# Making half of an FFN chunk on VectorE, from PSUM, instead of on ScalarE

## What was changed

ScalarE makes the tanh alone. VectorE makes half from the same PSUM slot with one operation (times 0.5, plus the bias column), right ahead of the gate and behind the wait for the tanh; a new semaphore, `h_half`, is raised by it, and the gate waits for that semaphore. TensorE's hidden product, which waited for the tanh of the chunk two before, now waits for its half, since that is the slot's last reader.

```diff
+        h_half = sig("h_half", FC)
...
-                pe.wait_ge(h_tanh.sem, h_tanh.upto(f, c - 2))
+                pe.wait_ge(h_half.sem, h_half.upto(f, c - 2))
                 product(hidden[:, c % 2, 0:STEP],
...
             def tanh_chunk(f, c):
                 act.wait_ge(h_ready.sem, h_ready.upto(f, c))
                 act.wait_ge(h_gate.sem, h_gate.upto(f, c - 2))
-                act.activation(half[:, c % 2, :], hidden[:, c % 2, 0:STEP], ACT.Identity,
-                               bias=col[:, C_B1 + c:C_B1 + c + 1], scale=0.5)
                 act.activation(tanh[:, c % 2, :], hidden[:, c % 2, 0:STEP], ACT.Tanh,
                                bias=col[:, C_B1 + c:C_B1 + c + 1], scale=0.5).then_inc(h_tanh.sem, 1)
...
             def gate_chunk(f, c):
                 dve.wait_ge(h_tanh.sem, h_tanh.upto(f, c))
+                dve.tensor_scalar(half[:, c % 2, :], hidden[:, c % 2, 0:STEP], 0.5, col[:, C_B1 + c:C_B1 + c + 1],
+                                  ALU.mult, ALU.add).then_inc(h_half.sem, 1)
+                dve.wait_ge(h_half.sem, h_half.upto(f, c))
                 dve.wait_ge(h_rounded.sem, h_rounded.upto(f, c - 2))
                 dve.wait_ge(h_left.sem, h_left.upto(f, c - 2))
                 dve.scalar_tensor_tensor(out=gate[:, c % 2, :], in0=tanh[:, c % 2, :], scalar=1.0,
```

More of the change, by code:

```diff
@@ L629, in _ @@
             for s in (xT_left, q_dve, v_copied, s_biased, s_peak, s_shifted, c_share, c_scaled,
-                      c_left, o_added, x1_scaled, x1_done, x1T_left, h_gate, h_left, y_added, z_scaled,
+                      c_left, o_added, x1_scaled, x1_done, x1T_left, h_half, h_gate, h_left, y_added, z_scaled,
                       z_done, z_stats, z_moments):
```

## What the kernel has to compute

```python
x = _rmsnorm(x + attn_out, alpha1, gamma1)
ff = jax.nn.silu(x @ w1 + b1) @ w2 + b2
x = _rmsnorm(x + ff, alpha2, gamma2)
```

## Where the time went without the edit

| what | value |
|---|---|
| median of 3 executions | 2756.17 us (2751.11 to 2759.13) |
| profiled execution, its own time | 2748.04 us |
| profiled execution, span of the core | 2745.8 us |
| mean granted TensorE clock, share of full speed | 0.978 |
| TensorE matmul (PE) busy | 2419.9 us, 88% |
| VectorE (DVE) busy | 1802.2 us, 66% |
| ScalarE (ACT) busy | 1307.3 us, 48% |
| GpSimd (POOL) busy | 919.5 us, 33% |

### Profiler output for the unedited kernel

One profiled execution on the slowest core, in us unless ns is written; L12 is line 12 of the kernel. 1 busy time (PEld: TensorE's weight loads), 2 busy tenths in 40 slices (PEclk: granted clock), 3 DMA queues, 4 the chain that ended last, 5 costly groups with the idle time before them and its releaser, 6 DMA issues. The chain is left out here.

```text
span 2745.8 us, 59849 instructions
## 1 busy us (share of the span) xinstructions
PE 2419.9 (88%) x19520; PEld 2311.8 (84%) x19520; DVE 1802.2 (66%) x4035; ACT 1307.3 (48%) x3068; POOL 919.5 (33%) x1124
## 2 busy tenths in 40 slices
PE   5888889889889888888888987699999999999996
PEld 5888888888888888888888887699999999999995
DVE  5555555545555655555554564588888888888886
ACT  4544544545445454444444444344444544454443
POOL 1112111211211211211121121266666666666665
PEclk8999999999999999999999999899999999999998
DMA  4001000100100100010010011111111111111111
GB/s 161 24 27 29 29 22 26 37 21 27 37 21 27 37 21 27 27 31 21 27 37 21 27 30 58 54 35 43 45 39 45 48 39 39 45 50 38 40 44 42
DMA packets 98627, 102.81 MB, mean 37 GB/s; under 512 B 33056, under 2 KB 94752, under 8 KB 98336
## 3 DMA queue, kind: packets, MB, share of 16 engines
q1 hardware_dynamic: 98592, 102.36, 12.4%
HBM read 70.60 MB, written 25.17 MB: 35 GB/s over the span
## 5 line engine op out<-in xcount | busy, mean ns | idle before, releaser
L731 DVE SCALAR_TENSOR_TENSOR gate<-tanh,half 128x256 f32<-128x256 f32 x384 | 202.6, 528 | 511.1 <-ACT tanh L568 504.3
L566 ACT ACTIVATE half<-hidden,col 128x256 f32<-128x256 f32 x384 | 181.9, 474 | 482.4 <-PE hidden L331 482.3
L331 PE MATMUL hidden<-x1T_hi,w_hi 128*128 128x256 f32 x1152 | 355.2, 308 | 58.9 <-DVE x1T_lo L723 58.9
L1088 PE MATMUL g_banks<-g_w_hi,g_hT_hi 128*128 128x384 f32 x1152 | 397.5, 345 | 3.3 <-issue 3.3
L822 POOL TENSOR_SCALAR power<-power 128x2 f32<-128x2 f32 x64 | 14.1, 221 | 1123.4 <-ACT squares L554 1123.4
L1088 PE MATMUL g_banks<-g_w_lo,g_hT_hi 128*128 128x384 f32 x1152 | 389.3, 338 | 0.0
L1088 PE MATMUL g_banks<-g_w_hi,g_hT_lo 128*128 128x384 f32 x1152 | 388.7, 337 | 0.0
L331 PE MATMUL hidden<-x1T_lo,w_hi 128*128 128x256 f32 x1152 | 331.4, 288 | 0.0
L331 PE MATMUL hidden<-x1T_hi,w_lo 128*128 128x256 f32 x1152 | 330.0, 286 | 0.0
L457 PE MATMUL y<-w_hi,h_hi 128*128 128x384 f32 x768 | 266.8, 347 | 61.8 <-ACT h_hi L574 33.6
L1397 POOL TENSOR_TENSOR g_side_lo<-g_side,g_side_hi 128x384 fp32r<-128x384 f32 x256 | 260.0, 1036 | 175.6 <-ACT g_side_hi L1184 175.5
(11 more groups left out here) (145 smaller groups left out, 6254.2 us busy)
## 6 DMA issues: line engine op xcount, KB each, us to landing
xT_in<-in_xT SPq DMA_DIRECT2D x32, 384.0 KB, 3.2
x_in<-in_x SPq DMA_DIRECT2D x32, 384.0 KB, 3.3
mid<-normed SPq DMA_DIRECT2D x32, 384.0 KB, 2.6
g_m_in<-mid SPq DMA_DIRECT2D x32, 384.0 KB, 3.2
g_m_res<-mid SPq DMA_DIRECT2D x32, 384.0 KB, 3.2
out<-g_result SPq DMA_DIRECT2D x32, 384.0 KB, 2.5
scratch<-scratch SPq DMA_DIRECT2D x128, 50.0 KB, 1.9
scratch<-in_weights SPq DMA_DIRECT2D x15, 384.0 KB, 6.3
```

The source lines that it names most:

```text
L331: mm = pe.matmul(out, left[u](k), right[w](k), start=(n == 0), stop=(n == len(terms) - 1))
L566: act.activation(half[:, c % 2, :], hidden[:, c % 2, 0:STEP], ACT.Identity, bias=col[:, C_B1 + c:C_B1 + c + 1], scale=0.5)
L731: dve.scalar_tensor_tensor(out=gate[:, c % 2, :], in0=tanh[:, c % 2, :], scalar=1.0, in1=half[:, c % 2, :], op0=ALU.add, op1=ALU.mult).the ...
L1088: mm = pe.matmul(banks[:, 3 + n % 3, 0:D], x[:, k, t * P:(t + 1) * P], w[:, r + k, :], start=(q == 0), stop=(q == len(terms) - 1))
```

## A guess before measuring

TensorE sets the end, halting where VectorE or ScalarE is late; 1.1 us plus 0.5 us make 1.6 us a step, times 32 steps 51 us: 2807 us, likeliest 2803 us as some steps may hide part, range 2772 to 2830 us.

## On the chip

Slower: a run takes 1.4% more time than it did.

The kernel after takes 2791.01 us (median, 2788.2 to 2793.61); the kernel before, run beside it, 2753.64 us. The ratio is 1.0136, with a 95% interval of 1.011 to 1.0162: slower by 37 us, in the forecast range and 12 us under the forecast.

The account below looks back on a forecast made before the run.

Parts of the forecast that it names:

- 1.1 us a step at its start: Ahead of the first down product: two halves lengthen VectorE's chain before the first remainder by 1.1 us, bounds 0.1 and 1.9.
- three times 0.17 us behind it: Both waits for the heads and one near the step's end: gate 0.17 us later, each wait grows so, 0.5 us a step.
- 538 ns: VectorE's half: time taken from its nearest relative, one operation from PSUM with scale and bias column over 256 elements.
- The way not to get slower: Beside GpSimd's addition: halves fill VectorE's time, no stretched gate saves 0.9 us a step, shorter ScalarE queue the rest; 2752 us; faster 0.05.

## Afterwards

### Why the prediction was right

The forecast was 2803 us, from 1.1 us a step at its start and three times 0.17 us behind it; the kernel after took 2791.0 us, against 2753.6 us of the kernel before. Both causes were where the forecast put them; the first was taken too large.

**The main cause** is VectorE's queue at the start of each of 32 steps. TensorE can't begin the second FFN product before the remainder of the first chunk, and VectorE makes that remainder behind softmax and two gates; the change put two halves of 0.48 us ahead of it. Over 28 steps in the middle, the second product began 0.85 us later in the step, of the 1.32 us that a step grew. With the halves of chunks 0 and 1 alone on VectorE the kernel took 2785.0 us against 2752.5 us: 33 us, most of the 37 us of the whole change. Where GpSimd's addition for the next residual, which runs beside the first gates of a step, was held back to chunk 8 in both kernels, nothing but the halves lengthened the stretch from `x1T_lo`, with which VectorE begins a step, to that first remainder: from 5.71 to 6.74 us in one step of each. The kernels then lay 47 us apart (2746.1 and 2699.3 us).

**The smaller cause** was forecast too: a gate comes later everywhere, because the half stands behind the tanh on another engine instead of ahead of it. The forecast was 0.17 us at three places, twice for the scaled heads and once near the end of the step. The mean wait for the heads grew from 1.28 to 1.44 us, and the wait near the end of the step grew by 0.16 us. In chunks 4 to 11 the gate starts 1.06 us behind the end of the hidden product in the median, 0.91 us before: from the start of the half to that of the gate it is 0.52 us, and the tanh comes 0.37 us earlier. With the halves of chunks 2 to 11 alone on VectorE the kernel took 2769.4 us against 2752.5 us, 17 us; three places of 0.16 us in 31 steps give 15 us.

**Mis-sized: the start of a step.** The forecast took 1.1 us for it, between 0.1 and 1.9 us. Two halves in VectorE's queue cost 1.03 us where no gate is stopped beside them, but GpSimd's addition hid a part: the time for which it stretched gates fell from 1.3 us a step to 1.0 us. In 20 of 28 steps of the kernel before it already stopped the first gate, and that gate ended with the addition, 5.60 us behind the start of `x1T_lo`; with a half ahead of it, it ended at 5.64 us. So the half ahead of the first gate cost little in those steps. What is left is 0.85 us. The forecast had gone by one step in which the second gate was stopped, which was so in 8 of the 28. The half itself took 481 ns; the 538 ns taken for it came from an operation with both factors in columns, which took 532 to 548 ns in all its 128 runs.

**The way not to get slower**, that the halves fill VectorE's time beside the addition and no gate is stretched any more, did not come about. In one step of the kernel after the addition ran from 881.38 to 883.21 us, and the first gate, now half a microsecond later, ran into it and took 1.60 us; the first gate was stopped in all 28 steps. The half, which reads PSUM, took 0.47 us beside the same addition. That it is now always the first gate that is stopped is not the loss: with the addition held back in both kernels they lay further apart (47 us) than with it (37 us).

**Not the PSUM slot.** TensorE waited 40.8 us in 1350 us for the half of the chunk two before, a wait that looks like the price of the change. With the slot returned late in the kernel before, and nothing else changed, TensorE waited 48.0 us for it and the kernel took 2756.8 us against 2752.5 us. The later wait for the gate's rounded part and remainder shrank from 52 to 15 us.

**What moving the addition gave.** With GpSimd's addition held back to chunk 8 and nothing else changed the kernel before took 2699.3 us against 2748.3 us: 49 us, 1.6 us a step, more than the 1.3 us by which the mean gate was stretched. The traces show two parts, over the 28 steps. The second FFN product began 1.13 us earlier in the step (6.48 us behind the start of `x1T_lo` against 7.61). The other 0.53 us is less busy time of TensorE, whose granted clock fell to the lower of its two levels, 1.2 GHz, in 4 steps instead of 13 (mean 0.995 against 0.985). In the kernel before, the 9 steps in which it fell shortly after the second product had begun took 53.8 to 54.0 us, the 19 others 51.8 to 52.3 us. Why it fell less often stays open.

### What to carry to other kernels

Before work moves to an engine with idle time in the mean, look for the places where the other engines wait for that engine: here VectorE was busy 66% and still last three or four times a step. A moved operation costs there what the shorter queue of the other engine doesn't give back: two halves 1.03 us at the start of a step, where VectorE had no idle time to fill, and a half 0.16 us where VectorE waited for the tanh, which came 0.37 us earlier. A new wait in the trace is not its price; hold back the same release without the work and see whether the time moves. Where two operations on one engine queue sit close to another engine's long operation, a small shift decides which of them is stopped, so test both kernels with that operation moved away.

### What the runs showed of the hardware

A VectorE operation with two SBUF inputs, the gate, is held while GpSimd adds two SBUF tensors: 1.35 us in one step of the kernel before and 1.60 us in one of the kernel after, ending 0.28 and 0.29 us behind the addition, against 0.43 us alone, and the trace counts the hold as busy time. One with a PSUM input, the half, kept to 466 to 486 ns in all 384 runs of it. The Trainium skill (SBUF — State Buffer, Who interferes with whom) says that a VectorE instruction with two SBUF inputs contends with a GpSimd instruction that reads SBUF, that the later one blocks, and that one with at most one SBUF input doesn't contend outside some faster modes; the traces agree. Not expected was the size: GpSimd's one addition a step, moved behind chunk 8, took the kernel before from 2748.3 to 2699.3 us, more than the change itself cost, though it stopped another gate there for 1.01 us: TensorE's wait near the end of a step stayed at 0.57 us, against 0.58 us.
